# First attention: VectorE takes the last step's reciprocals ahead of the next pair's low keys

**Profile.** One profiled execution on the slowest core, in us unless ns is written; L12 is line 12 of the kernel. 1 busy time (PEld: TensorE's weight loads), 2 busy tenths in 40 slices (PEclk: granted clock), 3 DMA queues, 4 the chain that ended last, 5 costly groups with the idle time before them and its releaser, 6 DMA issues.

```text
span 532.5 us, 10616 instructions
## 1 busy us (share of the span) xinstructions
PE 467.7 (88%) x3463; PEld 367.9 (69%) x3463; DVE 360.0 (68%) x715; ACT 256.1 (48%) x540; POOL 228.3 (43%) x229
## 2 busy tenths in 40 slices
PE   0689999999968878999999985899989999999991
PEld 0567666667646667888888864887877877776871
DVE  4567777777767656777877794766346666666377
ACT  0567777777833354344534440421236666763110
POOL 3322323232352433330233210623758888885650
PEclk9999999999998999999999998659989999999997
DMA  6930000001990002000000108041575887877573
GB/s 190 362 131 1 1 2 0 0 2 56 380 356 0 2 3 78 1 1 0 0 0 0 45 35 314 3 155 62 205 241 172 257 289 263 272 251 243 159 217 119
DMA packets 29921, 64.80 MB, mean 122 GB/s; under 512 B 4673, under 2 KB 5185, under 8 KB 29505
## 3 DMA queue, kind: packets, MB, share of 16 engines
q1 hardware_dynamic: 21824, 47.77, 25.8%
q0 software_dynamic: 2560, 8.39, 4.8%
q10 hardware_dynamic: 5504, 8.23, 4.3%
HBM read 41.58 MB, written 22.81 MB: 121 GB/s over the span
## 4 chain that ended last, share of the span: by engine, by line
PE 58%; issue 17%; DVE 9%; POOL 8%; ACT 5%; DMA 1%; POOLq 1%; DVEq 0%; SPq 0%; ACTq 0%
PE banks L1276 9%; PE banks L1278 7%; PE banks L1277 7%; PE banks L1430 5%; PE banks L1644 5%; POOL GU L484 3%; PE banks L1487 3%; POOL xs L551 3%; PE banks L1473 3%; PE banks L1610 2%; PE banks L1538 2%; PE banks L1314 2%; PE banks L1326 2%; PE banks L1390 2%; DMA X<-in_x 1%
## 5 line engine op out<-in xcount | busy, mean ns | idle before, releaser
L560 POOL TENSOR_TENSOR Wl<-GU,Wh 128x1024 fp32r<-128x1024 f32 x31 | 73.6, 2373 | 0.3 <-issue 0.3
L484 POOL TENSOR_TENSOR GU<-GU,rsums 128x512 f32<-128x512 f32 x32 | 34.8, 1088 | 86.7 <-DVE rsums L901 86.7
L1276 PE MATMUL banks<-Wh,SXh 128*128 128x256 f32 (+1 forms) x156 | 51.1, 328 | 3.7 <-DVE SXl L1157 1.8
L521 POOL TENSOR_TENSOR XNTh<-KTh,block_mask 128x512 fp32r<-128x512 f32 x16 | 16.7, 1042 | 80.9 <-DVE KTl L989 80.9
L610 ACT ACTIVATE GU<-banks,neg_max 128x512 f32<-128x512 f32 x64 | 43.3, 683 | 13.4 <-DVE neg_max L896 13.4
L896 DVE TENSOR_REDUCE neg_max<-banks 128x1 f32<-128x512 f32 x64 | 41.1, 684 | 11.4 <-PE banks L1314 10.9
L1278 PE MATMUL banks<-Wh,SXl 128*128 128x256 f32 (+1 forms) x156 | 47.9, 307 | 0.0
L1277 PE MATMUL banks<-Wl,SXh 128*128 128x256 f32 (+1 forms) x156 | 47.8, 307 | 0.0
L707 ACT ACTIVATE GU<-banks 128x512 f32<-128x512 f32 x32 | 19.1, 596 | 55.1 <-PE banks L1473 55.1
L1326 PE MATMUL banks<-ident,GU 128*128 128x128 f32 x256 | 35.5, 282 | 9.0 <-POOL GU L484 7.2
L1326 PEld LDWEIGHTS banks<-ident,GU 128*128 128x128 f32 x256 | 28.5, 144 | 16.7 <-issue 10.4
(11 more groups left out here) (213 smaller groups left out, 1211.4 us busy)
## 6 DMA issues: line engine op xcount, KB each, us to landing
xs<-zeros SPq DMA_DIRECT2D x8, 1024.0 KB, 14.0
GU<-in_w_all SPq DMA_DIRECT2D x16, 512.0 KB, 5.1
CTX<-xs SPq DMA_DIRECT2D x31, 256.0 KB, 2.9
ys<-CTX ACTq DMA_DIRECT2D x31, 256.0 KB, 2.2
lora_in<-in_w_all SPq DMA_DIRECT2D x9, 256.0 KB, 2.8
X<-in_x SPq DMA_DIRECT2D x4, 512.0 KB, 6.3
CTX<-in_ctx_t SPq DMA_DIRECT2D x1, 2048.0 KB, 8.5
lora_out<-in_w_all SPq DMA_DIRECT2D x8, 256.0 KB, 2.9
```

The source lines that it names most:

```text
L484: gp.tensor_tensor(p_rows(n, 0), p_rows(n, 0), rsums[:, 2 * n:2 * n + 1].broadcast_to([P, D]), op=ALU.mult).then_inc(a_norm, 1)
L560: gp.tensor_tensor(Wl[:, v, 0:W_GU], w_gu, Wh[:, v, 0:W_GU].bitcast(F32), op=ALU.subtract).then_inc(r_wlg, 1)
L1276: pe.matmul(out, lhs_h, rhs_h, start=first, stop=False)
```

**Old kernel.**

| | before |
|---|---|
| median of 3 runs | 532.02 us (531.63 to 532.16) |
| profiled execution, its own time | 534.26 us |
| its span in the trace | 532.5 us |
| TensorE matmul busy (PE) | 467.7 us, 88% |
| VectorE busy (DVE) | 360.0 us, 68% |
| ScalarE busy (ACT) | 256.1 us, 48% |
| GpSimd busy (POOL) | 228.3 us, 43% |
| granted TensorE clock, mean | 0.964 |
| first attention | from about 24 to 150 us |

**Computes.**

```python
def _L0_xattn_ref(x, init, Wq, bq, Wk, bk, Wv, bv):   # x: layer-normed rows, init: ctx
    q = jnp.einsum('dc,bct->btd', Wq, init) + bq
    k = jnp.einsum('dc,bct->bdt', Wk, init) + bk[None, :, None]
    R = jnp.einsum('btd,bds->bts', q, k)               # 512 x 512 scores of a batch
    attention = jax.nn.softmax(R, axis=-1)
    v = jnp.einsum('oc,bct->bto', Wv, x) + bv
    out = jnp.einsum('bts,bsc->bct', attention, v)
    return out

x = x + _L0_xattn_ref(_layernorm(x), ctx, ...)
...
```

**Patch.** VectorE's list for a pair is reordered. The reciprocals of the fourth step (`n` = 3) stood in the third step, behind its copy; now they stand at the end of the second step, ahead of the low keys of the next pair (in the last pair, which has no next keys, at the same place). The other reciprocals, the waits and all other engines' lists stay.

```diff
             def pair(base, p):
                 for n in range(STEPS):
                     evacuate(base, p, n)
-                    if n + 1 < STEPS:
+                    if n + 1 < STEPS and n != 2:
                         reciprocals(base, p, n + 1)
-                    elif p + 1 < PAIRS:
+                    elif n == 3 and p + 1 < PAIRS:
                         reciprocals(base, p + 1, 0)
                     if n == 0 and p == PAIRS - 1:
                         aggregate(1, 0)
...
                         if n == 1:
                             statistics(count(base, p, 1, -1), a_x, count(base, p, 1, 0))
+                    if n == 1:
+                        reciprocals(base, p, 3)
                     if n < 2 and p + 1 < PAIRS:
                         low(n, base, p + 1)
                     if n == 3 and p + 2 < PAIRS:
```

**After the run.**

| | before | after |
|---|---|---|
| median | 531.84 us (531.63 to 532.16, 4 runs) | 526.35 us (525.58 to 527.09, 4 runs) |
| profiled execution, its own time | 534.26 us | 526.02 us |
| its span in the trace | 532.5 us | 524.3 us |
| VectorE's idle time ahead of the low keys, one pair | 0.92 us | 0.34 + 0.41 us, with the reciprocals between |
| TensorE's waits for GpSimd's rows, 40 to 140 us | 5.6 us | none |

What follows compares the result with a forecast made beforehand. TensorE's nearly back-to-back matmuls were taken to bound the first attention, with ScalarE nearest behind. Removing 7 x 0.86 = 6.0 us of waits, less a little for ScalarE's thin margin, gave 526.2 us, range 525.0 to 528.8.

Steps and rivals of the forecast that it cites:

- VectorE's idle time: First attention, VectorE ahead of the low keys: 0.92 us idle, to take 0.16 us of reciprocals without delaying the keys.
- GpSimd would be done before TensorE's next scores end: Fourth step's rows: GpSimd normalises from about 67.25 to at most 68.5 us; TensorE's next scores end at 69.59 us.
- the wait would go and nothing take its place: TensorE's 0.86 us wait ahead of the fourth step's transposes goes in seven pairs; ScalarE, the nearest limit, still keeps up.
- 0.5 and 0.3: Next pair's scores: VectorE takes their maxima about 0.5 us earlier, and ScalarE then gains about 0.3 us.
- The sum: First attention: TensorE's wait of 0.86 us in each of seven pairs with a successor, 6.0 us in all.
- ScalarE's thin margin: Before the next pair's first copy: 0.55 us idle plus about 0.3 us gained just covers 0.86 us; a little taken off.
- The way to a slower kernel: VectorE stands at reciprocals behind late sums, next scores lose some 0.2 us in seven pairs: about 533.4 us, chance 0.03.

**Why the prediction was right.**

The main cause of the measured outcome: the change lets GpSimd normalise the fourth step's rows before TensorE has ended the scores that come ahead of their transposes, and so takes away a wait of TensorE in the seven of the eight pairs that have a successor. In the trace before, these seven waits were 1.09, 0.86, 0.86, 0.86, 0.85, 1.09 and 1.09 us, 6.7 us in all; with the change there are none. With GpSimd alone held at its old place, behind VectorE's copy, and everything else as changed, the kernel took 531.39 us, against 525.70 us for the changed kernel and 532.10 us for the kernel before on the same chip. The stretch of the attention tells the same with less scatter: 117.65 and 117.59 us before, 110.66 and 110.68 us with the change, 117.25 us with GpSimd held. So without GpSimd's earlier start the gain is not there. ScalarE's half of the rows was early too in every kernel that gained, and it was never held by itself. Before the change it ended at 69.81 us, ahead of GpSimd's 70.39 us but behind the scores' end at 69.59 us; what it would cost alone is not shown.

Point by point:

- That the reciprocals would go into VectorE's idle time and delay no low keys was right. They started 0.03 us behind the end of the read of the sums (65.36 and 65.39 us in one pair), and the low keys started 0.71 us behind the start of ScalarE's key activation, before and after. The idle time itself was not the point: with the reciprocals directly behind the low keys the kernel took 526.91 us, 1.2 us more than with the change and 5.2 us less than before, though VectorE again stood idle for 0.92 us ahead of the low keys.
- That GpSimd would be done before TensorE's next scores end was right, with 1.3 us to spare. Its instruction fell from 1.26 to 1.04 us, since VectorE's layer norm of the next pair no longer runs at its start. This is worth nothing here, as the spare time is larger than the 0.22 us.
- That the wait would go and nothing take its place was right. VectorE took the maxima of the next pair's second scores 0.55 us earlier, counted from the start of its first scores (3.31 us instead of 3.86), and ScalarE its exponentials 0.42 us earlier (4.16 instead of 4.58). The forecast had 0.5 and 0.3. ScalarE's 0.55 us of idle time ahead of the next pair's first copy were used up to 0.04 us (73.22 to 73.26 us), so the margin was as thin as forecast, but it did not run out.
- The size was a little off. The sum took the wait of one pair, 0.86 us, seven times: 6.0 us, less 0.2 us for ScalarE's thin margin. But the waits differ by pair, 0.96 us on average. The prediction itself quoted 5.6 us for six of them, which makes 6.5 us for seven. And nothing had to be taken off. The traces give 6.9 to 7.0 us for the attention (117.65 and 117.59 us before, 110.66 and 110.68 us after). The medians differ by 5.5 us in the first comparison (531.84 and 526.35 us) and by 6.4 us in the second (532.10 and 525.70 us). The intervals of their ratios, 0.9872 to 0.9923 and 0.9835 to 0.9911, reach up to 6.8 us and 8.8 us, so 6.9 us lies just outside the first and within the second. Why the first medians show less than the attention gained is open. That the forecast of 526.2 us lay 0.15 us from the first median is therefore partly luck: its sum was too small by about 1 us against the traces.
- The way to a slower kernel, VectorE standing at late sums while other work is ready, happened once, in the last pair, and cost nothing. The copy of the third step stood 1.96 us behind the start of its transposes instead of 0.66 us, because the reciprocals ahead of it waited 1.18 us for the sums. TensorE waited there for ScalarE's copy, 1.56 us before and after, since ScalarE casts a weight tile for 1.5 us in between.

The two profiled executions differ by 8.2 us (534.26 and 526.02 us), more than the medians. The attention is 7.0 us of this, and 1.15 us is TensorE's clock behind the attention: from the first low-rank product to the second attention's first queries the first trace of before took 183.55 - 152.23 = 31.3 us, the second 183.24 - 153.08 = 30.2 us, the changed kernel 175.82 - 145.66 = 30.2 us. It is no part of the gain. The second trace of before, without that stretch, was of an execution of 534.11 us all the same; both are longer than each of the 17 other executions of that kernel (529.41 to 533.78 us), and why is not known. So the difference of two traced executions is not the gain, while the stretch of the attention repeated within 0.1 us in two traces of each kernel.

**What to carry to other kernels.**

When an engine waits for a short chain through two others, look where the chain's first small instruction stands in its engine's list and when its input was ready; here 0.16 us of reciprocals stood 1.9 us behind their input and held up TensorE for 0.96 us on average in each of seven pairs. It is enough to be ahead of the moment when the waiting engine comes by, and more gains nothing but safety: with the reciprocals behind the low keys GpSimd's rows were ready 0.06 us ahead of their use instead of 1.34 us, and a pair took 0.12 us more, since in three of the seven pairs the rows then came 0.26 to 0.28 us late. Take the size from the sum of the waits over all rounds, not from one of them, and check the slack of each engine behind the wait, as the second in line here had 0.04 us left.

**What the runs showed of the hardware.**

Where a GpSimd instruction and VectorE's layer norm (a tensor_scalar from SBUF to SBUF) overlapped, the one that started second was lengthened. Where VectorE started first (68.97 us, GpSimd 69.13 us, before) it kept its 0.53 us and GpSimd took 1.26 us instead of 1.04. Where GpSimd started first (68.24 us, VectorE 68.67 us, reciprocals behind the low keys) GpSimd kept its 1.04 us and VectorE took 0.90 us instead of 0.54. Behind the attention a layer norm of VectorE took 3.28 us, started 0.43 us behind the first of two GpSimd instructions that together took 7.01 us; the changed kernel's timeline there:

```profile
147.94 7.01 POOL L499 TENSOR_TENSOR Wl<-GU,Wh 128x1536 fp32r<-128x1536 f32 x2
```

```profile
148.37 3.28 DVE L819 TENSOR_SCALAR GU<-X,mean_var,rstd 128x512 f32 x1 [0.29 <-issue]
```

It ended at 151.65 us, 0.28 us behind the end of the first of the two, which took 3.43 us. TensorE then stood 1.43 us for this layer norm. The Trainium skill, page "SBUF — State Buffer", section "Who interferes with whom", says that a VectorE instruction in one of its two-port modes, which a tensor_scalar can enter, and a GpSimd instruction contend for a shared port pair: whichever issues first holds it for its whole instruction, and the other blocks fully. The three overlaps agree as to who pays; no run shows the mode. The one that came second needed less past the other's end than it takes alone: VectorE 0.28 to 0.29 us (alone 0.54 us), GpSimd 0.89 us (alone 1.04 us).

TensorE's granted clock fell to the lower of its two levels, 1.2 GHz, behind the attention in some executions only. These are the windows view's stretches of 2 us in the first trace of the kernel before, and of the same work in the second one (stretch, length, busy us of PE, PEld, DVE, ACT, POOL, granted clock, DMA share, GB/s):

```profile
159.60:161.60 2.00, 2.00 (x10) 1.99 (x10) 1.86 (x3) 0.28 (x1) 2.00 (x2) 0.50 0.00 0
```

```profile
160.47:162.47 2.00, 2.00 (x11) 1.22 (x10) 1.86 (x3) 0.28 (x1) 2.00 (x2) 1.00 0.00 0
```

In both TensorE had stood 1.43 to 1.44 us and then 0.37 us shortly before, so the same program with the same waits ran once at 0.50 and once at 1.00. Of the six traces of this study two show the fall behind the attention, the first of before and the one with GpSimd held; what decides it is not shown.
